# Two heads at once in the maximum pass of a causal attention: row halves of the array and a ring of two bank pairs

## Chip, core and metric

One Trainium2 chip, one core of it. The metric is the device time of one execution in microseconds (us). The kernel before takes 832.29 us, the median of 3 runs (830.98 to 832.81).

## What is computed

Two transformer layers over 2048 tokens of width 128. The change touches only the first one's causal attention, 16 heads of width 8:

```python
S, NUM_HEADS, D_K = 2048, 16, 8
mask = jnp.where(jnp.triu(jnp.ones((S, S), dtype=bool), k=1), -jnp.inf, 0.0)
Q, K, V = (heads(WQ), heads(WK), heads(WV))              # x @ W, split in heads
score = jnp.einsum('bhqd,bhkd->bhqk', Q, K) / jnp.sqrt(D_K) + mask
score = score - jnp.max(score, axis=-1, keepdims=True)
score = jnp.exp(score)
score = score / jnp.sum(score, axis=-1, keepdims=True)
out = jnp.einsum('bhqk,bhkd->bhqd', score, V)
return out.transpose(0, 2, 1, 3).reshape(B, S, E) @ WO
```

Around it stand modulated layer norms, a path-selecting feed-forward, a block-local linear attention and a mixture of 8 experts; they are the same in both kernels.

## The kernel before, in words

All engines are programmed by hand: each engine's block is one instruction stream, executed in order, and every hand-over is a semaphore.

**The heads in memory.** Q and K are kept as three bf16 parts each, so that a product of two heads (width 8) becomes nine products of parts: 72 rows of a contraction. `QS` and `KS` (lines 133 and 134) hold these rows for a group of four heads, in two buffers; the rows come back from DRAM in the order of the tables `RUNS` (line 313) by `load_heads` (line 408), 3 DMAs for `KS` and 5 for `QS`, all on SyncE's queue. Rows 96 to 103 hold ones in `KS` and, in `QS`, the negated row maxima in two bf16 parts.

**Items, units, pieces.** An item is one group of heads and one chunk of 512 queries (16 items). A unit (160 of them) is one block of 128 keys against the chunk, for the four heads; 96 units are 512 queries wide, the 64 on the diagonal are 512, 384, 256 and 128 wide. Before an item's units can run, its maxima must be known: a separate pass of pieces (640 before). A piece (`score_piece`, line 1293) is 128 queries against up to 512 keys for one head, 96 rows deep; on the diagonal a second matmul adds the causal mask. VectorE takes the maximum of each (`maxima`, line 899) into `tmax`. `hosted(u)` (line 348) says which pieces of a later item are issued inside unit u.

**TensorE's order in a unit** (lines 1369 to 1386): score of head 0, the first quarter of the hosted pieces, score 1, the next quarter, and so on; behind score 3 come first the four `values` matmuls of unit u - 2 (f32, 32 output rows for each head, so four of them stand side by side in the array), then the last quarter. At the end of a unit may come `turn_maxima` (line 1314: four transposes that bring an item's maxima into rows) or `turn_output` (line 1322).

**PSUM banks**: 0 to 2 scores, 3 to 5 a ring of three pieces, 6 both kinds of turns, 7 the output sums. ScalarE does one exponential for each score (line 672). VectorE does the pieces, `split_maxima`, `maxima_rows` (line 918, the copy of the maxima into `QS`), `copy_item` and `finish_item`. A piece waits until VectorE has read the piece three before it:

```python
if a >= 3:
    pe.wait_ge(a_maxed, a - 2)
o = ps[:, 3 + a % 3, 0:w]
ins = mm(o, QS[0:ROWS, g % 2, j, P * (CT * c + qi):P * (CT * c + qi) + P],
         KS[0:ROWS, g % 2, j, CW * kc:CW * kc + w], True, kc < c)
```

In the trace the source line of every matmul is that of the helper `mm` (line 1235): pieces are the group `ps<-KS,QS` (moving tensor first, then the loaded one), scores are `ps<-QS,KS`, values are `ps<-pT,Vg`, the mask is `ps<-causal,identb`.

## Time and profile before

| | us |
|---|---|
| time, median of 3 runs | 832.29 |
| span of the profiled execution | 831.3 |
| before the first piece | 54.1 |
| from the first piece to the last values | 54.1 to 521 |
| TensorE busy, whole span | 717.1 |
| VectorE busy | 601.5 |
| ScalarE busy | 435.9 |

The profiled execution's own time beyond its span is in no view; its span lies 1.0 us under the median of the runs, inside their spread. How to read it: the span is one execution; a matmul's duration in the trace holds its latency, and its end is modelled, so the distance between the starts of two successive matmuls tells what one costs the engine, not its duration. The group lists give busy time, mean nanoseconds of one, and the idle time just before with what ended it.

### The profile page before, as it was taken

How to read it: one execution, taken by the hardware profiler on the slowest of the kernel's cores; microseconds unless marked ns; L12 is line 12 of the kernel's file. 1: busy time of each engine (PE TensorE's matmuls, PEld its weight loads, DVE VectorE, ACT ScalarE, POOL GpSimd, SP SyncE). 2: the span in 40 equal slices, each digit the busy share in tenths (PEclk: the TensorE clock that was granted, in tenths of full speed). 3: DMA queues.
4: the chain of work that ended last, by engine and by line, in shares of the span. 5: the costliest groups of instructions: out<-in, count | busy, mean ns of one | idle time of the engine just before them, and what ended most of it. 6: DMA issues, size and time to landing. Idle time of an engine off the chain costs nothing.

```text
span 831.3 us, 12185 instructions
## 1 busy us (share of the span) xinstructions
PE 717.1 (86%) x4454; PEld 353.2 (42%) x4454; DVE 601.5 (72%) x1377; ACT 435.9 (52%) x827; POOL 151.7 (18%) x204
## 2 busy tenths in 40 slices
PE   5639989999999999999999999599799999832990
PEld 3512322233334333343333333345567777721780
DVE  6639889988888999888996753648795676750333
ACT  2501446576776666666667777233355556301530
POOL 5700000100003111010110112201130003254442
PEclk9855699999999999999999999889899999955995
DMA  5669600000430002500000000500000000002105
GB/s 129 151 120 135 161 1 1 1 2 1 59 57 2 2 1 40 76 1 1 2 2 0 2 1 1 227 1 1 1 1 1 1 2 27 11 16 66 32 27 165
DMA packets 30223, 31.66 MB, mean 38 GB/s; under 512 B 3892, under 2 KB 26492, under 8 KB 29892
## 3 DMA queue, kind: packets, MB, share of 16 engines
q1 hardware_dynamic: 28372, 28.35, 15.9%
q0 software_dynamic: 1792, 2.54, 1.0%
q8 instruction: 35, 0.57, 0.3%
q14 instruction: 24, 0.20, 0.1%
HBM read 20.64 MB, written 11.12 MB: 38 GB/s over the span
## 4 chain that ended last, share of the span: by engine, by line
PE 69%; DVE 19%; DMA 4%; issue 3%; ACT 2%; SPq 2%; POOL 1%; POOLq 0%; DVEq 0%; ACTq 0%
PE ps L1235 66%; DVE tmax L904 8%; SPq L373 2%; DMA QS<-qk_parts_dram 2%; DVE stats L801 1%; DVE KS L1058 1%; POOL slot_in_dram L595 1%; DVE nrm L815 1%; DVE QS L922 1%; PE ps L1326 1%; DMA KS<-picked_dram 1%; ACT pT L672 1%; DVE mv L806 1%; PE ps L1595 1%; DVE pT L1006 0%
## 5 line engine op out<-in xcount | busy, mean ns | idle before, releaser
L904 DVE TENSOR_REDUCE tmax<-ps 128x1 f32<-128x512 f32 (+3 forms) x640 | 349.1, 603 | 69.7 <-PE ps L1235 67.3
L672 ACT ACTIVATE pT<-ps 128x512 f32<-128x512 f32 (+3 forms) x640 | 298.5, 537 | 187.0 <-PE ps L1235 184.6
L1235 PE MATMUL ps<-KS,QS 96*128 96x512 bf16 (+3 forms) x640 | 228.3, 370 | 27.6 <-DMA QS<-qk_parts_dram 18.2
L1235 PE MATMUL ps<-QS,KS 104*128 104x512 bf16 (+3 forms) x640 | 221.8, 354 | 3.3 <-ACT pT L672 1.6
L1235 PE MATMUL ps<-pT,Vg 128*32 128x512 f32 (+3 forms) x1280 | 151.3, 545 | 0.4 <-ACT pT L672 0.2
L1235 PEld LDWEIGHTS ps<-KS,QS 96*128 96x128 bf16 x640 | 63.5, 99 | 178.8 <-DVE tmax L904 132.2
L573 POOL TENSOR_SCALAR_AFFINE_SELECT pT<-pT 128x512 f32<-128x512 f32 x64 | 40.8, 637 | 418.5 <-ACT pT L672 418.5
L1235 PEld LDWEIGHTS ps<-QS,KS 104*128 104x128 bf16 x640 | 62.6, 99 | 72.1 <-ACT pT L672 32.0
L1235 PE MATMUL ps<-hT,pfold 128*128 128x512 f32 x128 | 60.1, 592 | 0.0
L743 ACT ACTIVATE KS<-ps 128x1024 f32<-128x1024 f32 x32 | 32.8, 1024 | 51.3 <-PE ps L1235 51.3
L1235 PE MATMUL ps<-causal,identb 128*128 128x128 bf16 x256 | 59.7, 234 | 0.0
L508 POOL TENSOR_TENSOR rstd<-ve,neghalf 128x4 f32<-128x4 f32 x20 | 20.5, 1024 | 156.7 <-DVE ve L810 156.7
L1235 PEld LDWEIGHTS ps<-pT,Vg 128*32 128x32 f32 x1280 | 25.5, 108 | 51.7 <-ACT pT L672 41.4
L1235 PE MATMUL ps<-KS 128*128 128x128 f32 x256 | 35.7, 282 | 5.7 <-DVE KS L1058 5.4
L1058 DVE SCALAR_TENSOR_TENSOR KS<-ps,KS 128x1024 f32<-128x1024 f32 x32 | 38.8, 1214 | 1.2 <-ACT KS L744 1.2
L1235 PEld LDWEIGHTS ps<-Vg,pT 128*128 128x128 f32 x256 | 33.4, 192 | 13.9 <-issue 13.2
L595 POOL DMA_INDIRECT slot_in_dram<-nrm,slot_w x32 | 31.4, 982 | 35.3 <-issue 20.1
L1066 DVE TENSOR_TENSOR pT<-ps,blockmask 128x512 f32<-128x512 f32 x32 | 22.1, 690 | 21.4 <-PE ps L1235 21.1
L1235 PEld LDWEIGHTS ps<-KS 128*128 128x128 f32 x256 | 31.1, 192 | 8.6 <-DVE KS L1058 8.6
L744 ACT ACTIVATE KS<-KS 128x1024 f32<-128x1024 f32 x32 | 33.8, 1057 | 1.0
L1235 PEld LDWEIGHTS ps<-causal,identb 128*128 128x128 bf16 x256 | 26.5, 103 | 13.0 <-issue 0.7
L1235 PE MATMUL ps<-Vg,pT 128*128 128x17 f32 x256 | 30.9, 253 | 0.0
(200 smaller groups left out, 671.8 us busy)
## 6 DMA issues: line engine op xcount, KB each, us to landing
QS<-in_L_ffn_w_dram SPq DMA_DIRECT2D x2, 2048.0 KB, 10.1
KS<-qk_parts_dram SPq DMA_DIRECT2D x9, 384.0 KB
qk_parts_dram<-shared SPq DMA_DIRECT2D x24, 128.0 KB, 2.5
picked_dram<-zeros SPq DMA_DIRECT2D x1, 2048.0 KB, 22.3
KS<-picked_dram SPq DMA_DIRECT2D x8, 256.0 KB, 4.7
QS<-qk_parts_dram SPq DMA_DIRECT2D x6, 256.0 KB
slot_in_dram<-zeros SPq DMA_DIRECT2D x1, 1320.0 KB, 17.1
QS<-qk_parts_dram SPq DMA_DIRECT2D x3, 384.0 KB
```

The lines of the kernel that those rows point to most:

```text
L373: sp.dma_start(dst, src).then_inc(s, 16)
L508: pool.tensor_tensor(rstd[:, k % 2, :], ve[:, k % 2, :], neghalf[:, :], ALU.pow).then_inc(rstd_ready, 1)
L573: pool.affine_select(out=pm, in_=pm, compare_op=ALU.is_ge, fill=0.0, base=0, pattern=[[0, HG], [1, P]], channel_multiplier=-1).then_inc(di ...
L595: pool.indirect_dma_start(slot_in[:, :], bass.IndirectOffsetOnAxis(ap=slot_w[:, k, i:i + 1], axis=0), nrm[:, i, :], None, bounds_check=SLO ...
L672: act.activation(pT[:, u % 3, j, off:CW], ps[:, n % 3, off:CW], ACT.Exp, scale=SCALE)\
L743: link(act.activation(eq_, ps[:, 2 + 2 * (n % 2):4 + 2 * (n % 2), :], ACT.Relu, scale=-1.0))
L744: act.activation(eq_, eq_, ACT.Exp, scale=-1.0).then_inc(f_exp, 1)
L801: ins = dve.bn_stats(stats[:, i, :], rows(i))
L904: dve.tensor_reduce(tmax[:, it % 2, HG * qi + j, kc:kc + 1], ps[:, 3 + a % 3, 0:w], AX.X, ALU.max).then_inc(a_maxed, 1)
L1058: dve.scalar_tensor_tensor(feat[:, n % 2, :, :], ps[:, 2 + 2 * (n % 2):4 + 2 * (n % 2), :], 1.0, expq[:, n % 2, :, :], ALU.add, ALU.max).t ...
L1066: dve.tensor_tensor(am[:, n % 2, :].rearrange("p (t q) -> p t q", t=CT), ps[:, 6, :].rearrange("p (t q) -> p t q", t=CT), blockmask[:, :]. ...
L1235: return pe.matmul(o, lhsT, rhs, start=start, stop=stop, skip_group_check=True)
```

## The change

The same pieces, two heads at a time. The nine products of parts are laid out anew: eight of them (64 rows) in one half of the rows, the ninth in the other half. Heads 0 and 2 of a group have their 64 rows in rows 0 to 63, heads 1 and 3 in rows 64 to 127; the maximum pass contracts these 64 alone (it leaves the ninth product out of the maximum, which only shifts the exponent). A piece is now a pair of heads: two matmuls, one on each half of the rows, into two neighbouring banks, then for a diagonal piece two mask matmuls, then one semaphore increment. VectorE reduces both banks with one instruction (128 x 2 x w). Banks 3 to 6 become a ring of two bank pairs, and the turns of maxima and outputs take places in the same ring. The scores of odd heads contract 128 rows instead of 104. `maxima_rows` becomes two copies. The load of a group's heads becomes 18 DMAs instead of 8; the first group's `QS` is issued from ScalarE's queue.

```diff
+        RUNS = ([(0, 3), (0, 3), (0, 2), (2, 1)], [(0, 2), (0, 3), (1, 2), (0, 1), (2, 1)])
+        LAST_ROW = (HALF, 0)
+        MAX_ROW = (ROWS, 32)
+        SCORE_ROWS = (ROWS + 2 * HG, P)
+        LOADS = 2 * sum(len(runs) for runs in RUNS)
...
-        pieces = [(it, qi, j, kc) for it in range(ITEMS) for qi in range(CT) for j in range(HG)
+        pieces = [(it, qi, pr, kc) for it in range(ITEMS) for qi in range(CT) for pr in range(HG // 2)
                   for kc in range(items[it][1] + 1)]
...
+        ring = {}
+        for e in ([('piece', a) for a in range(piece_end[0])] + [('maxima', 0)]
+                  + [e for u in range(UNITS) for e in [('piece', a) for a in hosted(u)] + turns[u]]
+                  + [('output', ITEMS - 1)]):
+            ring[e] = len(ring)
+        def ring_bank(e):
+            return 3 + 2 * (ring[e] % 2)
...
+            act.wait_ge(heads_free[0], 1)
+            act.wait_ge(qk_stored[0], 16 * 6 * 2)
+            act.wait_ge(qk_stored[1], 16 * 6)
+            for dst, src in head_loads(0, 0, 0, 0, CW * (CH - 1)):
+                act.dma_start(dst, src).then_inc(heads_loaded[0], 16)
...
-                    dve.wait_ge(a_ready, a + 1)
-                    dve.tensor_reduce(tmax[:, it % 2, HG * qi + j, kc:kc + 1], ps[:, 3 + a % 3, 0:w],
-                                      AX.X, ALU.max).then_inc(a_maxed, 1)
+                    at, bank = HG * qi + 2 * pr, ring_bank(('piece', a))
+                    dve.wait_ge(ring_filled, ring['piece', a] + 1)
+                    dve.tensor_reduce(tmax[:, it % 2, at:at + 2, kc], ps[:, bank:bank + 2, 0:w],
+                                      AX.X, ALU.max).then_inc(ring_free, 1)
...
+            def ring_turn(e):
+                if ring[e] >= 2:
+                    pe.wait_ge(ring_free, ring[e] - 1)
+                return ring_bank(e)
...
-                if a >= 3:
-                    pe.wait_ge(a_maxed, a - 2)
-                o = ps[:, 3 + a % 3, 0:w]
-                ins = mm(o, QS[0:ROWS, g % 2, j, P * (CT * c + qi):P * (CT * c + qi) + P],
-                         KS[0:ROWS, g % 2, j, CW * kc:CW * kc + w], True, kc < c)
+                bank = ring_turn(('piece', a))
+                for odd in range(2):
+                    j, rows = 2 * pr + odd, slice(HALF * odd, HALF * odd + HALF)
+                    ins = mm(ps[:, bank + odd, 0:w], QS[rows, g % 2, j, P * (CT * c + qi):P * (CT * c + qi) + P],
+                             KS[rows, g % 2, j, CW * kc:CW * kc + w], True, kc < c)
                 if kc == c:
-                    ins = mm(o[:, w - P:w], identb[:, :], causal[:, :], False, True)
-                ins.then_inc(a_ready, 1)
+                    for odd in range(2):
+                        ins = mm(ps[:, bank + odd, w - P:w], identb[:, :], causal[:, :], False, True)
+                ins.then_inc(ring_filled, 1)
```

How the instructions move. First TensorE in a wide unit in the middle of the attention, in the kernel before (`KS,QS` is a piece, `QS,KS` a score, `pT,Vg` the values):

```order
L1235 MATMUL ps<-KS,QS 128x512
L1235 MATMUL ps<-causal,identb 128x128
L1235 MATMUL ps<-QS,KS 128x512
L1235 MATMUL ps<-KS,QS 128x512
L1235 MATMUL ps<-QS,KS 128x512
L1235 MATMUL ps<-KS,QS 128x512
L1235 MATMUL ps<-QS,KS 128x512
L1235 MATMUL ps<-KS,QS 128x512
L1235 MATMUL ps<-QS,KS 128x512
L1235 MATMUL ps<-pT,Vg 32x512 x4
```

The same kind of unit in the changed kernel, where the helper's line is 1266:

```order
L1266 MATMUL ps<-QS,KS 128x512
L1266 MATMUL ps<-KS,QS 128x512 x2
L1266 MATMUL ps<-QS,KS 128x512 x2
L1266 MATMUL ps<-KS,QS 128x512 x2
L1266 MATMUL ps<-causal,identb 128x128 x2
L1266 MATMUL ps<-QS,KS 128x512
L1266 MATMUL ps<-pT,Vg 32x512 x4
```

The four single pieces between the scores have become two pairs, one behind score 0 and one behind score 2, and no piece follows the values any more; scores and values are as many as before.

VectorE around the hand-over of one item to the next, before (`tmax` the maxima of pieces, `QS` the copy of an item's maxima, `shared` with 128x512 an item's output sums):

```order
L904 TENSOR_REDUCE tmax<-ps 128x1 x4
L922 COPY QS<-ps 8x4x512
L904 TENSOR_REDUCE tmax<-ps 128x1 x16
L931 COPY shared<-ps 128x512
L904 TENSOR_REDUCE tmax<-ps 128x1 x4
```

And in the changed kernel:

```order
L933 TENSOR_REDUCE tmax<-ps 128x2 x2
L953 COPY QS<-ps 8x2x512
L954 COPY QS<-ps 8x2x512
L933 TENSOR_REDUCE tmax<-ps 128x2 x8
L962 COPY shared<-ps 128x512
L933 TENSOR_REDUCE tmax<-ps 128x2 x2
```

Half as many reductions of twice the size, one copy more, and the same places for everything else.

## Rows read from the trace of the kernel before

**Rows 1.** The page: the span
```profile
span 831.3 us, 12185 instructions
```

**Rows 2.** The page's groups: out<-in, count | busy us, mean ns | idle before, releaser
```profile
L904 DVE TENSOR_REDUCE tmax<-ps 128x1 f32<-128x512 f32 (+3 forms) x640 | 349.1, 603 | 69.7 <-PE ps L1235 67.3
...
L1235 PE MATMUL ps<-KS,QS 96*128 96x512 bf16 (+3 forms) x640 | 228.3, 370 | 27.6 <-DMA QS<-qk_parts_dram 18.2
...
L1058 DVE SCALAR_TENSOR_TENSOR KS<-ps,KS 128x1024 f32<-128x1024 f32 x32 | 38.8, 1214 | 1.2 <-ACT KS L744 1.2
```

**Rows 3.** Windows: length; PE, PEld, DVE, ACT, POOL busy; PEclk, DMA share, GB/s
```profile
500.00:516.00 16.00, 14.72 (x103) 4.86 (x102) 6.08 (x13) 11.84 (x29) 2.55 (x4) 1.00 0.01 2
170.00:250.00 80.00, 79.21 (x516) 27.80 (x509) 69.06 (x129) 55.98 (x116) 4.44 (x7) 1.00 0.20 31
428.00:495.00 67.00, 66.83 (x460) 24.07 (x458) 47.01 (x91) 52.07 (x111) 4.46 (x7) 1.00 0.00 1
62.00:97.00 35.00, 32.85 (x116) 10.31 (x117) 28.98 (x57) 7.60 (x17) 2.55 (x4) 0.52 0.95 174
97.00:170.00 73.00, 67.06 (x420) 21.09 (x418) 68.31 (x127) 43.54 (x86) 5.10 (x8) 1.00 0.01 2
```

**Rows 4.** Timeline of TensorE in one wide unit: start us, duration us, what
```profile
228.41 1.06 PE L1235 MATMUL ps<-pT,Vg 128*32 128x512 f32 x8
229.40 0.39 PE L1235 MATMUL ps<-KS,QS 96*128 96x512 bf16 x1
...
230.51 0.22 PE L1235 MATMUL ps<-causal,identb 128*128 128x128 bf16 x1
230.56 0.38 PE L1235 MATMUL ps<-QS,KS 104*128 104x512 bf16 x1
...
231.00 0.38 PE L1235 MATMUL ps<-QS,KS 104*128 104x512 bf16 x1
231.31 1.06 PE L1235 MATMUL ps<-pT,Vg 128*32 128x512 f32 x8
```

**Rows 5.** Timeline of VectorE in the same stretch
```profile
229.83 2.48 DVE L904 TENSOR_REDUCE tmax<-ps 128x1 f32<-128x512 f32 x4 [0.56 <-PE ps L1235]
```

**Rows 6.** Timeline of TensorE: narrow values, and what follows them
```profile
430.59 0.43 PE L1235 MATMUL ps<-pT,Vg 128*32 128x128 f32 x8
430.95 0.39 PE L1235 MATMUL ps<-QS,KS 104*128 104x512 bf16 x1
```

**Rows 7.** Timeline of TensorE in the feed-forward: a contraction of 9 rows between deep ones
```profile
580.88 0.83 PE L1235 MATMUL ps<-w2s,pT 105*128 105x128 f32 x6
581.55 0.39 PE L1235 MATMUL ps<-identf,hT 128*128 128x128 f32 x2
581.77 0.83 PE L1235 MATMUL ps<-w2s,pT 105*128 105x128 f32 x6
582.53 0.84 PE L1235 MATMUL ps<-hotT,spread 9*96 9x512 bf16 x3
583.31 0.66 PE L1439 MATMUL ps<-identf,nrm 128*128 128x128 f32 x4
```

**Rows 8.** Lines by form, 100 to 560 us: maxima, and the copy of an item's maxima
```profile
L904 DVE TENSOR_REDUCE tmax<-ps 128x1 f32<-128x512 f32 x408 | 259.8, 682 | 29.3 <-PE ps L1235 27.5
...
L904 DVE TENSOR_REDUCE tmax<-ps 128x1 f32<-128x128 f32 x52 | 14.3, 282 | 2.2 <-PE ps L1235 2.1
...
L922 DVE COPY QS<-ps 8x2048 bf16<-8x2048 bf16 x14 | 17.2, 1230 | 4.4 <-PE ps L1318 4.1
```

**Rows 9.** The chain that ended last (start, us, what), and SyncE's queue at the load
```profile
39.42 14.56 DMA QS<-qk_parts_dram
...
36.67 1.18 SPq L373 DMA_DIRECT2D KS<-qk_parts_dram  x3
37.90 1.83 SPq L373 DMA_DIRECT2D QS<-qk_parts_dram  x5
...
55.53 1.14 SPq L373 DMA_DIRECT2D KS<-qk_parts_dram  x3
```

More of the change, by code:

```diff
@@ L310, in adaln_two_layers, with head_loads @@
         eo = oT[:, :, 0:ET * D].rearrange("p b (s d) -> p b s d", s=ET)
-        RUNS = ([(0, 3)] * 3, [(0, 3), (1, 2), (0, 1), (2, 1), (0, 2)])
+        RUNS = ([(0, 3), (0, 3), (0, 2), (2, 1)], [(0, 2), (0, 3), (1, 2), (0, 1), (2, 1)])
         pairs = list(zip(*[[p for a, n in runs for p in range(a, a + n)] for runs in RUNS]))
-        assert sorted(pairs) == [(k, q) for k in range(3) for q in range(3)] and DK * len(pairs) <= ROWS
-        LOADS = sum(len(runs) for runs in RUNS)
+        assert sorted(pairs) == [(k, q) for k in range(3) for q in range(3)]
+        HALF = P // 2
+        assert pairs[-1] == (2, 2) and DK * (len(pairs) - 1) == HALF and all(r[-1] == (2, 1) for r in RUNS)
+        LAST_ROW = (HALF, 0)
+        MAX_ROW = (ROWS, 32)
+        SCORE_ROWS = (ROWS + 2 * HG, P)
+        LOADS = 2 * sum(len(runs) for runs in RUNS)
+        def head_loads(k, b, first, lo, hi):
+            dst, runs = ((QS, RUNS[1]), (KS, RUNS[0]))[k]
+            for odd in range(2):
+                at = HALF * odd
+                for a, n in runs:
+                    if (a, n) == runs[-1]:
+                        at = LAST_ROW[odd]
+                    src = qk_dram[k, first + odd:first + HG:2, a:a + n, :, lo:hi].rearrange("j a d s -> (a d) j s")
+                    yield dst[at:at + DK * n, b, odd:HG:2, lo:hi], src
+                    at += DK * n
         def heads_there(g):
@@ L920, in maxima_rows @@
                 g, c = items[it]
-                dve.wait_ge(m_turned, it + 1)
-                dve.tensor_copy(QS[ROWS:ROWS + 2 * HG, g % 2, :, CW * c:CW * c + CW],
-                                mps[ROWS:ROWS + 2 * HG, 0:CW].unsqueeze(1).to_broadcast([2 * HG, HG, CW]))\
-                   .then_inc(m_rows, 1)
+                dve.wait_ge(ring_filled, ring['maxima', it] + 1)
+                rows = ps[:, ring_bank(('maxima', it)), :].bitcast(BF16)[ROWS:ROWS + 2 * HG, 0:CW]
+                both = rows.unsqueeze(1).to_broadcast([2 * HG, HG // 2, CW])
+                dve.tensor_copy(QS[MAX_ROW[0]:MAX_ROW[0] + 2 * HG, g % 2, 0:HG:2, CW * c:CW * c + CW], both)
+                dve.tensor_copy(QS[MAX_ROW[1]:MAX_ROW[1] + 2 * HG, g % 2, 1:HG:2, CW * c:CW * c + CW], both)\
+                   .then_inc(ring_free, 1)
             def copy_item(it):
@@ L1364, in _, with hosted_pieces @@
                 if kb == 0:
-                    pe.wait_ge(m_rows, it + 1)
+                    pe.wait_ge(ring_free, ring['maxima', it] + 1)
                 if u == first_unit[CH * g]:
                     pe.wait_ge(vg_ready, g + 1)
+                def hosted_pieces(numbers):
+                    for a in numbers:
+                        if a in piece_end[CH - 1::CH]:
+                            new = items[pieces[a][0]][0]
+                            pe.wait_ge(heads_loaded[new % 2], heads_there(new))
+                        if a == piece_end[CH - 2]:
+                            pe.wait_ge(last_chunk_loaded, 16 * LOADS)
+                        score_piece(a)
                 hs = hosted(u)
@@ L1396, in turn_attn @@
                 ins.then_inc(at_turned, 1)
-            pe.wait_ge(o_normed, ITEMS)
+            pe.wait_ge(ring_free, len(ring))
             turn_attn(0)
```

71 lines of the change are left out of this document (27 added, 44 removed).

## The prediction

> **What bounds the kernel now.** I began with the page: the span is 831.3 us [rows 1]. The change sits in the attention, so I cut that into stretches and looked for the engine without idle time in each [rows 3]. From 170 to 250 us TensorE is busy 79.21 of 80 us, VectorE 69.06, ScalarE 55.98; from 428 to 495 us it is 66.83, 47.01 and 52.07 of 67. Both run at the full 2.4 GHz. There TensorE bounds the unit. From 97 to 170 us VectorE has 68.31 of 73 us and TensorE 67.06 (clock 1.00): that stretch has 6 or 5 1/3 pieces in a unit instead of 4, and VectorE bounds it together with TensorE. From 62 to 97 us the clock is at half (0.52), and both are nearly full.
>
> Busy time on TensorE holds latency, so I then read the starts in one wide unit [rows 4]. From values to values it takes 231.31 - 228.41 = 2.90 us. From 229.40 to 231.00 seven matmuls of 512 columns and one mask (0.05) start: 0.22 us each (512 columns at 2.4 GHz are 0.213). The sum of the unit: 4 scores and 4 pieces, 8 x 0.22 = 1.76; one mask, 0.05; the values, 229.40 - 228.41 = 0.99; and 0.10 ahead of the values (231.31 - 231.00 - 0.213). Together 2.90: nothing else is in it. VectorE works 2.48 us on its four maxima and then waits 0.56 us for TensorE [rows 5].
>
> **What a change of tile costs.** The values use 32 columns of the array for each head, everything around them all 128. Ahead of them lie the 0.10 us just found. Behind them: values of 512 columns last 0.99, of 128 columns 430.95 - 430.59 = 0.36 [rows 6]; the difference, 0.63 for 384 columns, is four passes at 2.4 GHz (0.64), so 0.36 less 0.213 for the 128 columns, 0.147 us, does not depend on the width. They hold the way back and the staggered weights of four tiles. So the trace shows about 0.10 us in and 0.10 to 0.15 us out at a change of the number of columns. For the rows I have one place: a contraction of 9 rows between deep ones [rows 7]. Six matmuls of 105 rows last 0.67 us when a 128-row matmul follows (581.55 - 580.88) and 0.76 when the 9-row one follows (582.53 - 581.77): 0.09 in. The three 9-row matmuls take 583.31 - 582.53 = 0.78 where 3 x 0.217 = 0.65 would be streamed: 0.13 out. The changed kernel goes from 128 rows to 64 and back at each of its 320 pairs.
>
> The Trainium skill says the same against this change: its page "TensorEngine Tiling (Array Packing)", under Key Properties, has it that a change of tiling mode, not just of tile, drains the engine. By that rule, and the trace agrees at 0.09 and 0.13 us, every pair pays twice; without it the time would be that of the first rival below.
>
> **The change, part by part.**
>
> TensorE's pairs. A wide pair was two pieces, 2 x 0.22 = 0.44 us. Now it streams 0.213 once, if the two halves run side by side, plus 0.22 for the two changes, plus the stagger of the second half's weights. That stagger has no row of its own: nothing at the least, 0.05 at the most (a mask, 128 columns of weights and of data, takes 230.56 - 230.51 = 0.05 us [rows 4]); I take 0.03, between the two. So 0.463, or about 0.025 more. Narrow pairs lose more, since the saving is streaming and the cost is not: 384 columns 0.33 before, 0.41 after; 256 columns 0.22 and 0.36; 128 columns 0.12 and 0.30. The masks are as many as before.
>
> The 80 pairs of the first four items lie in the stretch that VectorE shares. Of the other 240, 168 are wide and 24 each of 384, 256 and 128 columns: 168 x 0.025 + 24 x (0.08 + 0.14 + 0.18) = 4.2 + 9.6 = 13.8 us. In some units at the end of an item VectorE decides and hides some of it; I take off 2. **+11.8 us.** The ends: stagger 0, 240 x 0.03 = 7 us less; stagger 0.05, 5 more.
>
> The page "TensorE: Matmul & The Clock Gate" of the Trainium skill, in its part on packing small matmuls, lets LDWEIGHTS overlap running matmuls where the row groups differ and puts tiles some 4 ns apart. By it the stagger would be nothing and the sum 7 us lower; no row of this trace shows two row tiles side by side.
>
> VectorE's maxima. Four wide ones take 2.48 us [rows 5], the last of them some 0.68, so 0.60 for each, of which 512 elements make 0.533: 682 ns for 512 and 282 for 128 [rows 8] are 1.04 ns an element. Some 0.065 is fixed. A pair pays that once. The nearest row of a pair's size is the 128 x 1024 operation of 1214 ns [rows 2]: what one wide maximum (0.68 alone) and 512 more elements make, 1.21. So each pair saves 0.065. Where VectorE is the bound, in the first 80 pairs, that is 80 x 0.065 = **-5.2 us**; behind them it only lengthens waits. TensorE's own extra in that stretch, 80 x 0.05 = 4 us, is partly hidden by VectorE and partly repaid by the slow clock, at which a wide pair saves 0.43 us of streaming; I count both at nothing, with 3 us to either side.
>
> VectorE's copy of maxima. 1.23 us for 8 x 2048 [rows 8] becomes two of half the size: one fixed part more, 16 x 0.07, **+1 us** at most.
>
> The ring. Before, a piece could be filled three maxima ahead (3 x 0.60 = 1.8 us of VectorE's work), and turns had bank 6. Now it is two places, 2 x 1.13 = 2.3 us, shared with turns. A pair waits for the one two events before it; in a unit of 2.9 us with 2 pairs that was read long ago. After a maxima turn the second next piece waits for VectorE's copy, 1.3 us of work with the unit's other maxima before it, which fits in a unit. I cost it at nothing; the cover is the 0.56 us of slack in each unit [rows 5]. If that is gone, rival three.
>
> Scores of odd heads contract 128 rows instead of 104. Matmuls of 96 and 104 rows start at the same distance, 0.22 us [rows 4]: nothing.
>
> The load. 18 DMAs of the same bytes instead of 8. The first group's load is on the path: 14.56 us, TensorE waits for it 18.2 [rows 9, 2], with the engines' queues full (the stores issued behind it end at 55.53 [rows 9]). The issue of one costs 0.37 to 0.39 us [rows 9]. On SyncE, 8 for `KS` take 3.1 us, as long as 8 did; the 10 for `QS` go beside them from ScalarE, which has nothing else to do there. The stores queued behind move by nothing. From -2 (two queues at once) to +1.5 us (the loads share with the stores and end with them, at 55.5); I take 0. The last chunk's 18 issues, 7 us instead of 3, end at 63 us; their data are needed behind unit 8, eight units of 2.9 us or more after the first score.
>
> Sum: 11.8 - 5.2 + 1 = **+7.6 us**. The profiled span is 1.0 us under the median of the runs, so 832.3 + 7.6 = **840 us**.
>
> **Rivals.**
>
> 1. *No drain between 128 and 64 rows: faster.* Then a wide pair costs 0.235 and saves 0.2, narrow ones 0.15, 0.10 and 0.05: 168 x 0.2 + 24 x 0.3 = 41 us. VectorE takes over: of 80 us it already uses 69, less 0.065 a pair, so at most 14 are to be had, and item ends get none; some 36 remain. With -5 and +1: 832 - 40 = 792. It decides if the change of mode costs under 0.2 us a pair. For it: nothing in the trace has 64 rows in bf16. Against it: [rows 4, 6, 7]. 16%.
> 2. *Drain, but repaid.* No stagger, and VectorE better fed: 820 to 832, say 827. For it: waits of 69.7 us before VectorE's maxima [rows 2]. 16%.
> 3. *The ring couples.* A maxima turn now waits for its place behind pieces and the pieces behind it wait for the copy, and scores are queued behind both on TensorE. If each of 32 turns costs 0.5 us, +15: 855. It decides when a unit has under 0.3 us of slack. 8%.
> 4. *The halves do not run together*: the change doesn't do what it says. A wide pair costs 0.65; 240 x 0.25 more, 890. The four values side by side (8 matmuls in 0.99 us where singly 3.4) speak against. 4%.
> 5. *The clock.* Less streaming, and 2.4 GHz might not be granted. From 500 to 516 us it is, with TensorE waiting in each unit [rows 3]. Over 900. 2%.
>
> **How the numbers follow.** The forecast, drain and modest loss, has 54% and by itself 832 to 850. Range: 798 to 856; it leaves out most of rival 1 (13%), some of 3, all of 4 and 5, 20% in all. A measurement of this kernel can tell 0.2%, 1.7 us, from no change. Faster: rival 1 and most of 2, 0.29. The same: the rest of 2 and the forecast's low edge, 0.11. Slower: 0.60.
>
> **What would show it.** Starts in a wide unit: score to pair 0.22 + 0.09, the pair's second matmul within 0.05 of the first, pair to score 0.34 after its start or more; values to values 2.9 us as now. Maxima of 1.2 us, VectorE busy some 20 us less and waiting more. It is wrong if the next score starts 0.22 us after the pair, or if a wide unit is under 2.7 us, or if idle time before pieces grows with VectorE as releaser.

## The result, and the profile after

The changed kernel takes **835.61 us** (median of 8 runs, 834.05 to 836.84), the kernel before, run beside it, 831.42 us (829.94 to 833.75). The ratio is 1.005, 95% interval 1.0038 to 1.0063: **slower by 4.2 us**, about half of the forecast's 7.6. The profiled spans differ by 2.6 us only (833.9 against 831.3): the kernel before happened to be profiled in one of its longer executions; 95 other spans of it, from all the runs below, have their median at 829.7. Distances inside the two traces therefore account for 2.6 of the 4.2 us.

The page and its groups after the change (the answer to [rows 1, 2]; out<-in, count | busy us, mean ns | idle before, releaser):

```profile
span 833.9 us, 11888 instructions
...
L700 ACT ACTIVATE pT<-ps 128x512 f32<-128x512 f32 (+3 forms) x640 | 310.5, 534 | 177.1 <-PE ps L1266 166.3
L933 DVE TENSOR_REDUCE tmax<-ps 128x2 f32<-128x1024 f32 (+3 forms) x320 | 325.6, 1060 | 82.5 <-PE ps L1266 80.6
...
L1266 PE MATMUL ps<-KS,QS 64*128 64x512 bf16 (+3 forms) x640 | 119.9, 373 | 37.9 <-DMA QS<-qk_parts_dram 17.1
```

The windows (length; PE, PEld, DVE, ACT, POOL busy; PEclk, DMA share, GB/s), against [rows 3]:

```profile
97.00:170.00 73.00, 65.33 (x434) 19.71 (x439) 67.37 (x76) 46.64 (x91) 5.08 (x8) 1.00 0.08 25
170.00:250.00 80.00, 77.43 (x501) 21.34 (x508) 64.53 (x73) 57.66 (x115) 5.05 (x8) 1.00 0.21 31
428.00:495.00 67.00, 65.78 (x437) 19.12 (x447) 43.24 (x53) 53.88 (x107) 3.97 (x7) 1.00 0.00 1
```

In both later stretches TensorE and VectorE are less busy than before, and the kernel is not faster. The starts on TensorE in a wide unit, against [rows 4], show what a pair costs:

```profile
228.08 1.07 PE L1266 MATMUL ps<-pT,Vg 128*32 128x512 f32 x8
229.08 0.39 PE L1266 MATMUL ps<-QS,KS 104*128 104x512 bf16 x1
229.40 0.39 PE L1266 MATMUL ps<-KS,QS 64*128 64x512 bf16 x2
229.72 0.61 PE L1266 MATMUL ps<-QS,KS 128*128 128x512 bf16 x2
230.26 0.39 PE L1266 MATMUL ps<-KS,QS 64*128 64x512 bf16 x2
230.58 0.28 PE L1266 MATMUL ps<-causal,identb 128*128 128x128 bf16 x2
230.71 0.38 PE L1266 MATMUL ps<-QS,KS 128*128 128x512 bf16 x1
231.01 0.64 PE L1266 MATMUL ps<-pT,Vg 128*32 128x512 f32 x4
```

Score to pair is 0.32 us, of which the score streams for 0.213: 0.107 into the 64-row mode. Pair to the next deep matmul is 0.32 again: 0.107 out. The two matmuls of a pair last 0.39 together, where one alone lasts 0.38: they start together. A wide pair costs 0.213 + 0.107 + 0.107 = 0.427 us against 0.44 for two single pieces. The unit, values to values, is 231.01 - 228.08 = 2.93 us; it was 2.90.

**Where the time went.** I took the start of the values of every unit in both traces, and the difference of each distance to the next, and put the units into three classes: units 3 to 23 (the first three items), the units one and two places behind a turn of the maxima (24 of them; the turns are in units 37, 49, 57, 61, 77, 89, 97, 101, 117, 133, 145, 153, and those in units 1, 9 and 21 fall into the first class), and the other 112. Differences to the kernel before, in us, with those of kernels run below:

```
kernel                                first values  units 3-23  behind turns  other 112
the change                                   -0.24       -3.10         +4.48      +1.17
the same kernel, second trace (e1)           -0.20       -4.66         +5.86      +1.16
its pairs on 96 rows (e3)                    +3.03       -3.18         +6.69      -0.47
late pair behind turns (e14)                 -0.10       -3.62         +0.21      +1.17
single heads, four places (e5)               -2.42       -6.92         +0.23      -1.48
the same, two and two (e13)                  -2.28       -6.12         +2.06      -2.48
pairs on 96 rows, four places (e17)          -0.27       -4.50         +5.13      -1.20
halves, four places (e9)                     -0.45       -1.86         +7.53      +1.31
the same, late pair (e18)                    -1.59       -3.31         +0.31      +1.30
```

The second row is another execution of the changed kernel, and shows how finely the table can be read: the 112 ordinary units agree within 0.01 us, the other two classes differ by 1.4 to 1.6 us. The 112 ordinary units cost 1.17 us more, 0.01 each. The 24 units behind a turn cost 4.48 us (5.86 in the second trace). That is more than the whole difference. One of them, unit 38, in the timeline of the changed kernel (start us, duration us, engine, line, what, [idle before <-releaser]):

```profile
201.28 0.39 PE L1349 MATMUL ps<-identb,mhl 128*8 128x128 bf16 x4
...
201.59 0.28 PE L1266 MATMUL ps<-QS,KS 104*128 104x256 bf16 x1
201.91 0.70 DVE L953 COPY QS<-ps 8x1024 bf16<-8x1024 bf16 x1
...
201.94 0.23 PE L1266 MATMUL ps<-KS,QS 64*128 64x128 bf16 x2
...
202.22 0.38 PE L1266 MATMUL ps<-QS,KS 128*128 128x256 bf16 x2
...
202.62 0.69 DVE L954 COPY QS<-ps 8x1024 bf16<-8x1024 bf16 x1
...
203.37 0.39 PE L1266 MATMUL ps<-KS,QS 64*128 64x512 bf16 x2 [0.77 <-DVE QS L954]
203.69 0.28 PE L1266 MATMUL ps<-QS,KS 128*128 128x256 bf16 x1
```

The turn of the maxima (L1349) takes one of the two places. The first pair behind it takes the other. The second pair needs the turn's place, which VectorE gives back only when its second copy ends (202.62 + 0.69), and this pair stands behind score 2: score 3 and the values of the unit are queued behind it. From 100 to 520 us TensorE waits ten times so, 6.8 us in all, by the list of waits (what waits <- for what: us in total, times, longest):

```profile
PE ps L1266 <- DVE QS L954: 6.8, 10, 1.4
```

Before, the same source cost it 0.2 us: the turns had bank 6 to themselves, and the fourth piece of a unit stood behind the values.

### The profile page after: what moved, and what is told of

Read it like the earlier page. It is cut to its first block, busy times and chain, and to the rows that moved or that the text cites. A ratio compares the mean times of both kernels' runs of the same rounds, so it can differ in the third digit from the quotient of the medians.

```text
span 833.9 us, 11888 instructions
## 1 busy us (share of the span) xinstructions
PE 701.0 (84%) x4409; PEld 321.8 (39%) x4454; DVE 581.7 (70%) x1073; ACT 447.9 (54%) x827; POOL 151.4 (18%) x204
## 4 chain that ended last, share of the span: by engine, by line
PE 64%; DVE 21%; issue 4%; DMA 4%; ACT 3%; POOL 1%; SPq 1%; ACTq 0%; POOLq 0%; DVEq 0%
PE ps L1266 61%; DVE tmax L933 9%; ACT pT L700 2%; DMA QS<-qk_parts_dram 2%; DVE stats L829 1%; DVE KS L1089 1%; POOL slot_in_dram L617 1%; PE ps L1357 1%; SPq L397 1%; DVE QS L954 1%; DVE QS L953 1%; DVE nrm L843 1%; DMA KS<-picked_dram 1%; DVE mv L834 1%; PE ps L1631 1%
## 5 line engine op out<-in xcount | busy, mean ns | idle before, releaser
L700 ACT ACTIVATE pT<-ps 128x512 f32<-128x512 f32 (+3 forms) x640 | 310.5, 534 | 177.1 <-PE ps L1266 166.3
L933 DVE TENSOR_REDUCE tmax<-ps 128x2 f32<-128x1024 f32 (+3 forms) x320 | 325.6, 1060 | 82.5 <-PE ps L1266 80.6
L1266 PE MATMUL ps<-QS,KS 104*128 104x512 bf16 (+6 forms) x595 | 190.4, 355 | 8.8 <-issue 4.8
L1266 PE MATMUL ps<-KS,QS 64*128 64x512 bf16 (+3 forms) x640 | 119.9, 373 | 37.9 <-DMA QS<-qk_parts_dram 17.1
L1266 PEld LDWEIGHTS ps<-QS,KS 104*128 104x128 bf16 (+1 forms) x640 | 52.5, 97 | 151.2 <-ACT pT L700 99.3
L1266 PEld LDWEIGHTS ps<-KS,QS 64*128 64x128 bf16 x640 | 30.9, 93 | 126.6 <-issue 65.9
L1266 PE MATMUL ps<-causal,identb 128*128 128x128 bf16 x256 | 38.6, 236 | 0.0
L639 POOL DMA_INDIRECT picked_dram<-shared,to_row x24 | 22.9, 952 | 34.6 <-DVE shared L1251 31.6
```

The source lines that it names most:

```text
L639: pool.indirect_dma_start(picked[:, :], bass.IndirectOffsetOnAxis(ap=to_row[0:m, e, n:n + 1], axis=0), eo[0:m, e % 2, n, :], None, bounds_ ...
L700: act.activation(pT[:, u % 3, j, off:CW], ps[:, n % 3, off:CW], ACT.Exp, scale=SCALE)\
L933: dve.tensor_reduce(tmax[:, it % 2, at:at + 2, kc], ps[:, bank:bank + 2, 0:w], AX.X, ALU.max).then_inc(ring_free, 1)
L1266: return pe.matmul(o, lhsT, rhs, start=start, stop=stop, skip_group_check=True)
```

## The experiments

Each kernel was run beside the kernel before; its medians there lie between 831.2 and 832.0 us, so medians of different experiments can be compared within about 1 us, and each has its ratio with it.

**e1, the change again.**

> The changed kernel itself, as the yardstick of the others on the same chip. Both theories: 1.005 of the kernel before, 835 to 836 us. Theory A (changes between 128 and 64 rows cost the engine about 0.21 us a round trip, and that eats what the side-by-side halves save) and theory B (the changes of mode are nearly free; the loss is the ring of two places, shared with the turns) do not differ here.

835.53 us (6 runs) against 831.22; ratio 1.0053 (1.0041 to 1.0065).

Two executions of one kernel can also be compared here. In both the second pair of unit 78 waits 1.36 us for the copy of the maxima. TensorE's timeline of the first trace, the pair and the values behind it:

```profile
313.94 0.39 PE L1266 MATMUL ps<-KS,QS 64*128 64x512 bf16 x2 [1.36 <-DVE QS L954]
...
314.47 1.06 PE L1266 MATMUL ps<-pT,Vg 128*32 128x512 f32 x8
```

The same two of e1:

```profile
312.41 0.39 PE L1266 MATMUL ps<-KS,QS 64*128 64x512 bf16 x2 [1.36 <-DVE QS L954]
...
312.94 1.78 PE L1266 MATMUL ps<-pT,Vg 128*32 128x512 f32 x8
```

The windows of e1 (columns as above; PEclk is the third from the end):

```profile
312.00:314.00 2.00, 1.59 (x11) 0.35 (x11) 1.94 (x3) 0.38 (x1) 0.44 (x1) 0.79 0.00 0
314.00:316.00 2.00, 2.00 (x11) 0.96 (x7) 0.26 (x2) 0.03 (x1) 0.20 (x1) 0.50 0.00 0
```

In e1 the granted clock fell to 0.50 (1.2 GHz) behind the wait; in the first trace it stayed at 1.00. Units 78 and 79 together lose 2.2 us in e1 and 0.8 in the first trace: that is the whole difference of the two in the class behind turns.

**e2, the kernel before, its pieces on 64 rows.** The products of the last eight rows are left out.

```diff
-ins = mm(o, QS[0:ROWS, ...], KS[0:ROWS, ...], True, kc < c)
+ins = mm(o, QS[0:64, ...], KS[0:64, ...], True, kc < c)
```

> The kernel before, its single pieces contracted over 64 rows instead of 96 (rows 64 to 71, the ninth product, are left out of the maximum). Nothing else changes: no pairs, no new ring. Theory A: 640 round trips of 0.21 us = 137 us on TensorE; VectorE hides part in the first items, so slower by 100 to 135 us, and in the wide unit 0.32 us from score to piece and from piece to score, 3.7 us from values to values. Theory B: within 3 us of the kernel before, 0.22 us between starts, 2.9 us a unit.

939.27 us, ratio 1.1281 (1.1245 to 1.1317): 107 us for 640 pieces, 0.17 us each. TensorE's timeline, a score, a piece and its mask:

```profile
302.24 0.38 PE L1235 MATMUL ps<-QS,KS 104*128 104x512 bf16 x1
302.55 0.28 PE L1235 MATMUL ps<-KS,QS 64*128 64x256 bf16 x1
302.76 0.23 PE L1235 MATMUL ps<-causal,identb 128*128 128x128 bf16 x1
```

The timeline shows 0.31 from the score to a 64-row piece, 0.21 from it to the mask where 256 columns stream for 0.107: the change of mode, about 0.10 each way, exists for single matmuls too, as theory A had it. It is shown, and rival 1 is out. The six runs are far apart (931.55 to 982.28), but none is near the kernel before.

**e3, the change, both heads of a pair on 96 rows.**

```diff
-j, rows = 2 * pr + odd, slice(HALF * odd, HALF * odd + HALF)
+j, rows = 2 * pr + odd, slice(0, ROWS)
```

> The changed kernel, but both matmuls of a pair contract rows 0 to 95, so that they follow each other in the mode of the scores; for the odd heads this takes the maximum of a part of the products, which shifts the exponent only. Ring, pairs, reductions and loads stay as changed. Theory A: a wide pair 0.44 instead of 0.43 us, narrow ones 0.04 to 0.15 us cheaper: 5 us faster than the changed kernel, 829 to 832 us, about the kernel before less what VectorE saves plus what the ring costs. Theory B: the mode is not what costs, and one streaming of 512 columns more for each pair comes on top: slower than the changed kernel by 20 us or more.

839.29 us, ratio 1.0099 (1.0084 to 1.0114). Both expectations missed: theory A had it faster than the change, theory B 20 us slower. With no change of rows at its pairs it is 3.8 us slower than the change, so the changes of mode are not what made the change slow; the halves are worth that much to it. The table says where: they cost 1.6 us in the 112 ordinary units, but the first values come 3.3 us earlier (the maximum pass of item 0 runs at a granted clock of 0.50 there, where 512 columns stream for 0.43 us). Behind turns they give 2.2 against the first trace and 0.8 against the second, less than what two traces of one kernel differ by.

**e4, both pairs of a unit behind score 1.**

```diff
-hosted_pieces(hs[-(-len(hs) * j // HG):-(-len(hs) * (j + 1) // HG)])
+at = [0, 0, len(hs), len(hs), len(hs)] if len(hs) < 3 else [0, 2, 2, 3, 3] if len(hs) == 3 else [...]
+hosted_pieces(hs[at[j]:at[j + 1]])
```

> The changed kernel with the pairs of a unit next to each other: both behind score 1 in units of two, two behind score 0 and one behind score 2 in units of three. One round trip less in each such unit, some 120 units. Theory A: 0.21 us less in each wide unit, 2.6 instead of 2.85 us from values to values, 25 us in all, of which VectorE (2.3 us of maxima a unit plus the copies at item ends) leaves 12 to 22: 813 to 824 us. Theory B: the two places are filled at once and the next pairs wait for them longer: no gain or slower than the changed kernel by up to 10 us.

830.51 us, ratio 0.9989 (0.998 to 0.9998). That is 5 us faster than the change, and between the two theories, neither of which had it. The wide unit is 2.61 us as expected, and the 112 ordinary units gain 7.5 us on the change; but behind turns it loses 9.07 us where the change lost 4.48 (5.86): the hand-overs took part of it back.

**e5, single heads on 96 rows, and four places of one bank, shared with the turns.** The order of the kernel before, the change's loads and layout, and its four banks shared with the turns, but as four places of one bank.

```diff
-return 3 + 2 * (ring[e] % 2)
+return 3 + ring[e] % 4
...
-if ring[e] >= 2:
-    pe.wait_ge(ring_free, ring[e] - 1)
+if ring[e] >= 4:
+    pe.wait_ge(ring_free, ring[e] - 3)
```

> The changed kernel's loads, layout and shared ring, but pieces of one head again (96 rows, no change of mode; for odd heads the maximum of a part of the products), each with a bank of its own: a ring of four single banks that the turns share, VectorE reducing bank by bank, pieces placed as in the kernel before. Theory R (what costs is that a place is freed only with both banks read, so that TensorE is at most two pairs ahead and waits for the copy of maxima at each hand-over between items): about 5 us under the 96-row pairs in the later items, 831 to 834 us in all, no wait of 1 us before pieces at items 5, 7, 9, 11. Theory S (the sharing with the turns costs, whatever a place holds): like the 96-row pairs, 837 to 841 us.

**821.69 us**, ratio 0.9884 (0.9865 to 0.9903): 10 us faster than the kernel before and well under what any theory had. Sharing the ring with the turns costs nothing here, behind turns +0.23 us. So "the ring is shared" is not the cause. Most of the gain on the kernel before lies ahead of unit 24 (2.4 us at the first values, 6.9 in units 3 to 23); no run separates the ring's part in it from that of the load, the layout and the granted clock. I took the change's loss for "two places are too few" (called theory R from here on).

**e6, two instructions for the maxima of a pair.**

```diff
-dve.tensor_reduce(tmax[:, it % 2, at:at + 2, kc], ps[:, bank:bank + 2, 0:w], ...)
+dve.tensor_reduce(tmax[:, it % 2, at:at + 1, kc], ps[:, bank, 0:w], ...)
+dve.tensor_reduce(tmax[:, it % 2, at + 1:at + 2, kc], ps[:, bank + 1, 0:w], ...)
```

> The changed kernel with two reductions for each pair, one for a bank, and one increment behind the second. Theory D (VectorE bounds the hand-overs and the first items): its 320 added fixed parts of 0.065 us are 21 us, of which a quarter to a half is on the path, 5 to 10 us slower than the changed kernel: 840 to 846 us. Theory T (TensorE's changes of mode bound the whole attention): under 3 us slower, 835 to 838 us.

842.21 us, ratio 1.0120 (1.010 to 1.014), as theory D had it: 6 us slower than the change for 320 instructions that cost about 0.065 us more each, 21 us in all. Some of VectorE's time is on the path, then: 2.0 us of it ahead of unit 24 by the first trace of the change (3.5 by the second), the rest mostly behind turns, where the granted clock fell at unit 78 as in e1.

**e7, the first load by SyncE alone.**

```diff
-for dst, src in head_loads(0, 0, 0, 0, CW * (CH - 1)):
-    act.dma_start(dst, src).then_inc(heads_loaded[0], 16)
...
-load_heads(0, 0, 0, CW * (CH - 1), heads_loaded[0], (1,))
+load_heads(0, 0, 0, CW * (CH - 1), heads_loaded[0])
```

> The changed kernel with the first load of QS issued on SyncE's queue behind KS, as before the change. Whether the second queue is worth anything: if it is, the first piece starts up to 2 us later than in the changed kernel; if the load is bound by the transfers, as I took it, within 0.5 us. 834 to 838 us.

836.80 us, ratio 1.0062 (1.0045 to 1.0078): 1 us at most. The load is not where the loss is.

**e8, the last pair of every unit behind the values.**

```diff
+at = [0, 0, 0, 0, 1] if len(hs) == 1 else [0, 1, 1, 1, 2] if len(hs) == 2 else [0, 1, 2, 2, 3] if ...
```

> The changed kernel with the last pair of each unit right behind the values instead of behind score 2, so that TensorE goes from the values' mode to the pair's and then to the scores': one change of mode less in a unit, 0.11 us. Theory T: 0.11 us for some 130 units, at most 14 us, 8 to 14 us faster than the changed kernel, and 2.72 us from values to values. Theory R: TensorE's time is not what decides at the hand-overs, and the pair comes later in the unit, against the same wait: faster by 3 to 8 us only.

847.29 us, ratio 1.0181 (1.0162 to 1.020). All expectations missed. Two causes can be read. In a unit that turns the maxima, the late pair now delays the turn. And where a unit has one pair, three scores come in a row and the fourth waits for ScalarE. TensorE's timeline, one row at the turn in unit 37 and three in a unit of one pair:

```profile
201.11 0.38 PE L1349 MATMUL ps<-identb,mhl 128*8 128x128 bf16 x4 [0.76 <-DVE tmax L933]
...
448.18 0.82 PE L1266 MATMUL ps<-QS,KS 104*128 104x512 bf16 x3
449.32 0.39 PE L1266 MATMUL ps<-QS,KS 128*128 128x512 bf16 x1 [0.31 <-ACT pT L700]
449.64 0.64 PE L1266 MATMUL ps<-pT,Vg 128*32 128x512 f32 x4
```

ScalarE in the same unit had just stood idle for 0.62 us, for want of a score:

```profile
448.67 1.57 ACT L700 ACTIVATE pT<-ps 128x512 f32<-128x512 f32 x3 [0.62 <-PE ps L1266]
```

**e9, the halves on four places of one bank.** Each head of a pair has its own place and its own maxima instruction; order and position as in the change.

```diff
+for odd in range(2):
+    at, bank = HG * qi + 2 * pr + odd, ring_bank(('piece', a, odd))
+    dve.wait_ge(ring_filled, ring['piece', a, odd] + 1)
```

> Part undone: the ring of two bank pairs. The two heads of a pair still run on the two halves of the rows, right behind each other and at the same places of the order, but each head has a bank of its own in a ring of four, which the turns of the hand-over share, and VectorE takes each bank's maxima by themselves (0.60 us each, as before the change). Theory R (two places are too few at the hand-overs, some 6 us; the halves themselves cost next to nothing): the losses at items 5, 7, 9 and 11 go, and the time is 820 to 825 us. Theory T (TensorE's changes of mode cost the time, and the ring only moves it): 831 to 836 us, as the change. If VectorE's second instruction, 0.065 us times 320, is what decides at the hand-overs, it comes out near the kernel with two maxima instructions, 838 to 843.

839.17 us, ratio 1.0085 (1.0067 to 1.0103), in the range of the third reading. **Theory R falls**: with four places the losses behind turns do not go, they are +7.53 us, and the waits for the copy are as many and as long as in the change. By the list of waits from 100 to 520 us:

```profile
PE ps L1277 <- DVE QS L965: 6.7, 10, 1.6
```

The kernel that differs from this one in the ring alone is e6, which also takes the maxima bank by bank, and not the change: against it four places give 3 us (842.21 to 839.17, with intervals that touch), almost nothing of it behind turns (+7.90 there). The longest wait is at unit 78, where an item's sums are copied as well. VectorE's timeline, the second copy of the maxima:

```profile
315.01 0.69 DVE L965 COPY QS<-ps 8x1024 bf16<-8x1024 bf16 x1
```

TensorE's timeline behind it:

```profile
315.76 0.61 PE L1277 MATMUL ps<-KS,QS 64*128 64x512 bf16 x1 [1.65 <-DVE QS L965]
316.30 0.40 PE L1277 MATMUL ps<-QS,KS 128*128 128x256 bf16 x1
316.63 1.93 PE L1277 MATMUL ps<-pT,Vg 128*32 128x512 f32 x8
```

And the windows of that stretch:

```profile
314.00:316.00 2.00, 0.35 (x2) 0.10 (x1) 1.92 (x5) 0.38 (x2) 0.00 (x0) 0.57 0.00 0
316.00:318.00 2.00, 2.00 (x10) 0.31 (x9) 1.42 (x4) 0.38 (x1) 0.64 (x1) 0.50 0.01 4
...
320.00:322.00 2.00, 2.00 (x18) 0.68 (x16) 1.91 (x5) 0.81 (x4) 0.32 (x1) 0.72 0.00 0
322.00:324.00 2.00, 1.84 (x14) 0.60 (x16) 1.31 (x3) 1.56 (x4) 0.31 (x1) 1.00 0.02 4
```

TensorE works 0.35 of 2 us from 314 to 316, waiting for the same copy of the maxima, and the granted clock falls in that window: 0.57 is 0.3 us at full clock, so it fell at about 314.3, when the wait had just begun (315.76 - 1.65 = 314.11) and TensorE had stood twice for 0.35 us shortly before. It stays at 0.50 (1.2 GHz) until about 321, some 5 us behind the wait's end: the values take 1.93 us instead of 1.07. Units 78 and 79 lose 3.3 us here, where they lost 0.8 and 2.2 in the two traces of the change: most of what e9 loses more behind turns is this.

**e10, e11 and e12: the same with the pairs of a unit together; and the sums of an item copied by ScalarE**, once in the single-head kernel, once in the kernel with pairs together.

```diff
-dve.tensor_copy(oT[:, it % 2, :], ps[:, 7, :]).then_inc(o_copied, 1)
+act.activation(oT[:, it % 2, :], ps[:, 7, :], ACT.Copy).then_inc(o_copied, 1)
```

Of e10, the halves with pairs together:

> The same with four places of one bank each, and the two pairs of a unit issued together behind the second score, so that the array changes its rows twice in a unit, not four times: a wide unit takes 2.62 us of TensorE where the change takes 2.83. Theory T: 60 wide units of 0.2 us come back in full once the ring has four places: 10 to 14 us under the kernel of four places with pairs apart, 808 to 814 us. Theory R with D (VectorE and the hand-overs bound once two pairs come together): no more than 5 us under it, 816 to 821, since four banks are filled at once and VectorE's 2.4 us of maxima stand behind them.

Of e11, the single heads with the sums on ScalarE:

> The kernel with single-head pieces of 96 rows and the ring of four (821.7 us), with the sums of an item's output copied out of PSUM by ScalarE behind an exponential instead of by VectorE. Theory D (VectorE is what is late at a hand-over): its 0.70 us go out of the hand-over, up to 16 times 0.7, so 810 to 817 us. If the hand-over is bound by TensorE or by the ring's places: 820 to 823. If ScalarE is bound there: above 824.

Of e12, both:

> Both: the halves of the array's rows, four places, the pairs of a unit together, and the sums copied by ScalarE. Theory T with D: 800 to 811 us. Theory R alone: as the kernel with four places and the pairs together, within 2 us.

e10: 836.43 us, ratio 1.0052 (1.0039 to 1.0066), 15 us or more above all that was expected of it, and 2.7 us under e9. e11: 820.76 us, ratio 0.9861 (0.9843 to 0.9879), so VectorE's copy is not what bounds the hand-over of the single heads. e12: 833.94 us, ratio 1.0026 (1.0012 to 1.004), far above theory T with D, and 2.5 us under e10. So moving the copy is worth 2.5 us where the hand-overs lose most, and about nothing in the single-head kernel, with intervals that overlap. Neither it nor fewer changes of mode is what sets the halves behind.

**e13, the single heads on four places, but issued two and two.** Theory P came from laying unit 38 of three kernels side by side: the decisive thing is which instruction stands behind the blocked piece.

```diff
+at = [min(len(hs), 2 * (-(-(-(-len(hs) // 2)) * i // HG))) for i in range(HG + 1)]
+hosted_pieces(hs[at[j]:at[j + 1]])
```

> The fast kernel of single heads on 96 rows with four places (821.7 us), and one thing of the change put back: the pieces are issued two and two, behind scores 0 and 2 of a unit, instead of one behind each score. No change of mode, no two halves, the same ring. Theory P (placement: behind a turn of the maxima, the second piece of the second two needs the place that the turn still holds, and it stands ahead of the last score and of the values, where the single pieces have it behind the values): the losses in the units right behind a turn come back, 0.3 to 1.0 us in each of ten units and more in the first three items, 828 to 838 us. Theory M (the halves and their changes of mode made the 17 us between the two kernels with four places): 820 to 823 us.

825.52 us, ratio 0.9943 (0.9928 to 0.9959): between the two ranges, 3.8 us over the single heads one by one. Unit 58 loses 0.92 us and unit 78 1.55 (the change: 0.94 and 1.71), with no halves at all, so these losses are a matter of place. It gets some of it back in the next units, and the early lead stays.

**e14, the change, with the second pair behind the values in the units right behind a turn of the maxima, and in no other.**

```diff
+n, held = len(hs), any(w == 'maxima' for w, it2 in turns[u - 1]) if u else True
+at = [0, 1, 1, 1, 2] if n == 2 and held else [-(-n * i // HG) for i in range(HG + 1)]
+hosted_pieces(hs[at[j]:at[j + 1]])
```

> The change, with the second pair behind the values instead of behind score 2, in those units alone that come right behind a turn of the maxima. Theory P: units 58, 98 (0.95 each), 50, 62, 90, 102, 118 (0.3 to 0.4 each), 38 and 78 lose less, some 4 to 6 us in all: 829 to 832 us. Theory R2 (two places are too few at a turn wherever the pair stands, the wait only moves behind the values): 834.5 to 836.5 us.

829.91 us, ratio 0.9981 (0.997 to 0.9993): **5.7 us under the change, by the place of nine pairs**, as theory P had it. The loss behind turns goes from +4.48 (+5.86 in the second trace) to +0.21 us; the other 112 units stay as they were, and the first class gains 0.5 us, in which unit 22 is, also behind a turn. Unit 38, where the pair now finds its place free:

```profile
202.24 0.69 DVE L954 COPY QS<-ps 8x1024 bf16<-8x1024 bf16 x1
...
202.26 1.07 PE L1266 MATMUL ps<-pT,Vg 128*32 128x512 f32 x8
...
203.26 0.39 PE L1266 MATMUL ps<-KS,QS 64*128 64x512 bf16 x2
```

The same wait in the list from 100 to 520 us:

```profile
PE ps L1266 <- DVE QS L954: 1.1, 2, 0.9
```

VectorE's copy is as long as it was (0.69 us) and starts as late, 1.35 us behind the start of the turn (200.89; in the change 201.28, and the copy at 202.62). It is hidden now, because the values' 1.0 us go in front of the wait.

**e15 and e16: the third pair of an early unit late too; and the sums by ScalarE on top.**

```diff
+late = n == 3 and 'maxima' not in [w for w, it2 in turns[u]]
+at = [0, 1, 1, 1, 2] if n == 2 and held else [0, 1, 2, 2, 3] if late else [...]
```

Of e15:

> The same, and in units of three pairs, except those that turn maxima, the third pair behind the values too. Theory P: the kernel with a pair of every unit behind the values was 2.6 us ahead of the change at the first item's end and level with it by the fourth, so 0 to 3 us under the kernel with the late pair behind turns alone: 826 to 832 us. Theory S (a pair behind the values delays the next unit's first score, and ScalarE starves): 1 to 3 us above it.

Of e16:

> The same, with the copy of an item's output sums on ScalarE. It took 0.9 us from the single heads, and 2.5 us from the halves with pairs together. If VectorE is still what is late behind a turn, it takes 2 to 4 us here: 823 to 829 us; if not, within 1 us of the kernel without it.

e15: 828.30 us, ratio 0.9974 (0.996 to 0.9989). e16: 829.18 us, ratio 0.9973 (0.9961 to 0.9984). Small or nothing: once the copy of the maxima is covered, VectorE is no longer what is late.

**e17 and e18: e9 with both heads on 96 rows; and the halves on four places with the late pair.**

Of e17:

> The halves on four places of one bank (839.2 us), but both heads of a pair contract 96 rows, one behind the other: no halves, no change of mode. It stands between that kernel and the single heads issued two and two (825.5 us), from which it differs only in the order of the pieces (a pair of heads at a time) and in their number in a unit (by twos). Theory M (the halves themselves cost the 13.7 us between the two: the changes of mode, and the array's clock, which stays at 1.2 GHz up to 96 us in every kernel with halves): 824 to 829 us. Theory N (the order and the number by twos, and the adjacent places, do it): 836 to 841 us.

Of e18:

> The halves on four places of one bank, with the second pair behind the values in units right behind a turn of the maxima, and the third pair behind the values in units of three. Theory P: the wait of 1.65 us at unit 78 goes, and with it the 5 us in which the array runs at 1.2 GHz behind it, and the losses in units 22, 38, 50, 58, 62, 90, 98, 102: 8 to 12 us under the kernel without it, 827 to 831 us, and the granted clock is 1.00 from 300 to 350 us. If placement is not what waits there: 836 to 840.

e17: 831.03 us, ratio 0.9992 (0.9981 to 1.0002), between the two theories. With four places of one bank the ladder is now, from the single heads: 821.7; two and two 825.5 (place, +3.8); order and number by twos 831.0 (+5.5); the halves 839.2 (+8.1). By the ratios the steps are 4.9, 4.1 and 7.7. By the table the halves' 8 us are 2.5 in the 112 ordinary units, 2.4 behind turns and 2.6 in units 3 to 23. Only the first of these is far above what two traces of one kernel differ by, and 1.0 of the 2.4 lies in units 78 and 79, where the clock fell in both kernels. (That the clock stays at 1.2 GHz up to 96 us in every kernel with halves is not so: in e4, e10 and e1 it came back at 90 to 91 us.)

e17 also says what the places are worth to pairs on 96 rows. e3 has the same pairs on two places and takes 839.29 us: four places give 8.3 us, 3.3 of them at the first values (where e17 has had some microseconds at 2.4 GHz and e3 none), 1.3 in units 3 to 23, 1.6 behind turns and 0.7 elsewhere by the table. So the number of places does count, mostly ahead of the turns.

e18: 829.84 us, ratio 0.9985 (0.9974 to 0.9995): 9 us under the same kernel without the late pair, behind turns +7.53 becomes +0.31, and the granted clock stays at 1.00 from 300 to 350 us (0.93 before). Place is shown in this kernel too, as theory P had it, and with the wait gone the clock did not fall.

## Why the prediction was right or wrong

- *The sum.* Slower was right, but the 4.2 us are not made of the terms that the forecast added up. Two steps failed: the price of TensorE's pairs (+11.8 us forecast, +1.2 in the ordinary units measured), and the ring, put at nothing (+4.5 measured behind its turns). The two errors have opposite signs. That the direction came out right is luck: with the ring's loss taken away by placement (e14) the same pairs are faster than the kernel before (ratio 0.9981).
- *TensorE's pairs, +11.8 us: the step that failed by size.* Changes of mode were read rightly from a 9-row contraction (0.09 and 0.13 [rows 7]; measured 0.107 and 0.107, and 107 us in the experiment on the kernel before). That agrees with the drain at a change of tiling mode in the Trainium skill's "TensorEngine Tiling (Array Packing)", Key Properties. The stagger of 0.03 does not exist, and out was taken at 0.13. So a wide pair costs 0.427, not 0.463: it saves 0.013 instead of losing 0.025. Narrow pairs: 0.374, 0.32 and 0.267 where 0.41, 0.36 and 0.30 were forecast. With these, 24 x (0.044 + 0.10 + 0.147) - 168 x 0.013 = 7.0 - 2.2 = 4.8, less the 2 hidden, is 2.8 us, and the 112 ordinary units show 1.2. The page "TensorE: Matmul & The Clock Gate" of the Trainium skill, on packing small matmuls, puts tiles some 4 ns apart, and the forecast named that end and did not take it; the trace agrees with the page: one 64x512 pair lasts 0.39, a single matmul 0.38.
- *The ring, at nothing: the step that failed by reasoning.* "Fits in a unit" compared the copy (1.3 us) with the unit's slack on VectorE (0.56 us [rows 5]), not with what stands behind the pair that waits. It costs 4.5 us behind turns in one trace and 5.9 in the other, and taking it away by placement gave 5.7 us (e14). Rival 3 had the mechanism, down to "scores are queued behind both", at 0.5 us for each of 32 turns; it is the 15 turns of the maxima alone, up to 0.95 us in the unit behind them, and 1.7 in unit 78. Three of the largest losses (units 58, 78 and 98) are where an output turn falls into the same unit.
- *VectorE's maxima, -5.2 us.* The kernel was 3.7 us ahead at the end of the fourth item (start of the copy of its sums, 211.99 against 215.73), and 5.3 us in the second trace (210.46), both inside the 3 us to either side given. Maxima of 1.22 us, as written. Taking the second instruction back cost 6 us, but only 2.0 to 3.5 of them in the stretch of the first 80 pairs, for which the forecast had 5.2.
- *The copy of the maxima, +1.* Two of 0.70 and 0.69 instead of 1.23 [rows 8]: 0.16 more each time, 2.6 us of VectorE in 16 items where 1 was given at most, and it sits in the wait above.
- *Scores on 128 rows, 0*: right, 0.22 from score to score (two in 0.61 with latency). *The load, 0*: right within 1 us.
- *Rival 2* (no stagger, VectorE better fed) had the pair's price right and the end wrong: the time that it gives, 827, is about what the change takes once its second pair stands behind the values (829.9).
- *What would show it*: pair to score was to be 0.34 or more and is 0.32; the others came as written, score to pair 0.32, values to values 2.93. "Idle time before pieces grows with VectorE as releaser" was the sign named for a wrong forecast, and it is there.

What stays open: why units 3 to 23 gain 4 us more with single heads (e5) than with the change (2.3 against its second trace). Part is the clock (below); the rest was not separated from the order and number of pieces.

## What to carry to other kernels

A ring costs not only by its number of places but by what is queued behind the instruction that waits for one: read, at each hand-over, which instruction will be blocked and put the longest independent work ahead of it. Here that moved 5.7 us with nothing else changed, and the same copy, just as long, was hidden. Before crediting a packed form with its streams, count the changes of mode around it: at 0.107 us each way, two 512-column matmuls side by side save next to nothing, and narrower ones lose. A change with several parts should be laid out as a ladder of kernels; here four places of one bank, with the old single pieces, made the fastest kernels (821.7 and 820.8 us). And two traces of one kernel should be laid side by side before small differences between kernels are read: here they differed by 1.5 us in two of the classes.

## What the runs showed of the hardware

- The granted clock in the load. The four kernels with 96-row pieces on four places (e5, e11, e13, e17) reach 2.4 GHz between 56 and 60 us, for 3 us, and again between 66 and 70; they fall back between 76 and 82 us and are at 2.4 GHz again from 89 to 94 us on. Every kernel with halves stays at 1.2 GHz until 90 to 97 us, and so does e3, with 96 rows on two places, until 93: the halves alone are not the cause. Two windows of the single heads (e5), whose TensorE is busy nearly all the time from 64 us on:

```profile
64.00:66.00 2.00, 2.00 (x9) 0.96 (x8) 2.00 (x5) 0.00 (x0) 0.00 (x0) 0.50 0.31 41
70.00:72.00 2.00, 1.52 (x8) 0.42 (x7) 2.00 (x5) 0.27 (x1) 0.00 (x0) 1.00 1.15 141
```

The same two of the change, which has gaps at 64 us:

```profile
64.00:66.00 2.00, 1.39 (x7) 0.26 (x6) 1.00 (x1) 0.60 (x1) 0.00 (x0) 0.50 0.16 27
70.00:72.00 2.00, 1.75 (x7) 0.45 (x7) 1.89 (x4) 0.07 (x1) 0.00 (x0) 0.50 1.27 133
```

- The same wait may or may not cost the clock. Around the wait of 1.36 us in unit 78 the granted clock fell to 1.2 GHz in one execution of the change (e1) and stayed at 2.4 GHz in another; the fall cost 1.4 us. In e9 it fell as the wait of 1.65 us began and stayed down for 5 us behind it.
- Two row tiles of 64 rows start together, and the change of the number of rows costs the same 0.107 us in as out at 2.4 GHz, with 512, 384, 256 and 128 columns alike.
